# A written-out round loop, a block of values between two blocks of scores, and an earlier root on GpSimd

## What was changed

Three edits. The hardware loop is gone on all five engines: the rounds that were its body are written out as instructions. The values product, one step after both blocks of scores, becomes two steps: the first block of key rows (in the first layer, the whole) between the two blocks of scores, the second block where the product was. On GpSimd, the subtraction that gives the low part of x moves from the start of the period to behind the keys' mask (`align_split_low`, after `row_out`), and the low parts of the first encoding move from the end of the period to the next period, behind the root of the variance (`encode_first_low`, after `spread`); the root thus comes ahead of both.

```diff
-        def run_steps(fori, do):
+        def run_steps(do):
...
                 step("align_split", aligned)
                 step("scores_0", attend)
                 step("maxes_0", attend)
+                step("values_0", attend)
                 step("scores_1", attend)
                 step("spread", feed)
+                step("encode_first_low", project)
                 step("exps_0", attend)
-                step("values", attend)
+                step("values_1", attend)
                 step("maxes_1", attend)
                 step("exps_1", attend)
                 step("natural", project)
...
                 step("row", project)
                 step("keys_out", project)
                 step("row_out", project)
+                step("align_split_low", aligned)
                 step("feed", feed)
...
             rounds(0)
-            with fori(0, ROUNDS - 2) as it:
-                rounds(it + 1)
-            rounds(ROUNDS - 1)
+            for it in range(1, ROUNDS):
+                rounds(it)
             rounds(ROUNDS)
...
-            with sp.Fori(0, ROUNDS - 2) as it:
+            for it in range(ROUNDS - 2):
                 store(it, 1)
...
-            def values(u):
+            def values(u, b):
 
                 pe.wait_ge(row_rd, u.n + 1)
                 a_hi, a_lo = (ct_hi, ct_lo) if u.l == 0 else (enc_hi, enc_lo)
-                for b, (t, n) in enumerate(key_blocks(u.l)):
-                    out = bank2(BANK_V)[0:n, b, :]
...
+                t, n = key_blocks(u.l)[b]
+                out = bank2(BANK_V)[0:n, b, :]
+                for k in range(DT):
+                    three(out, a_hi[u.c][:, k, t:t + n], a_lo[u.c][:, k, t:t + n], w_hi[:, u.l, 2, k, :], w_lo[:, u.l, 2, k, :],
+                          k == 0, False)
+                mm = pe.matmul(out, ones_r[:, 0:n], bv_split[:, u.l, :], start=False, stop=True)
+                if b == len(key_blocks(u.l)) - 1:
+                    mm.then_inc(v_mm, 1)
+
+            def values_0(u):
+                values(u, 0)
+
+            def values_1(u):
+                if u.l > 0:
+                    values(u, 1)
...
         def _(pool):
-            def align_split(u):
+            def align_split_low(u):
                 pool.wait_ge(xhi_rd, u.b + 1)
                 pool.tensor_tensor(xt_lo[:], xt[u.c][:], xt_hi[:].bitcast(F32), ALU.subtract).then_inc(xlo_rd, 1)
...
-            def encode_first(u):
+            def encode_first_low(u):
+                if u.l > 0:
+                    return
                 for m in range(DT):
                     pool.wait_ge(x0hi_rd, u.b * DT + (m + 1))
                     pool.tensor_tensor(enc_lo[u.c][:, m, :], x0[u.c][:, m, :], enc_hi[u.c][:, m, :].bitcast(F32), ALU.subtract
```

More of the change, by code:

```diff
@@ L304, in run_steps @@
                 first = unit(0, 0, c)
-                for name in ("align_split", "align_scores", "align_probs", "align_turn", "align_out"):
+                for name in ("align_split", "align_split_low", "align_scores", "align_probs", "align_turn", "align_out"):
                     do(name, first)
@@ L549, in _ @@
             steps = dict(align_scores=align_scores, align_turn=align_turn, align_out=align_out,
-                         natural=natural, queries=queries, keys=keys, row=row, values=values,
+                         natural=natural, queries=queries, keys=keys, row=row, values_0=values_0, values_1=values_1,
                          scores_0=scores_0, scores_1=scores_1, mix=mix, norm=norm, feed=feed)
@@ L562, in do @@
                     steps[name](u)
-            run_steps(pe.Fori, do)
+            run_steps(do)
         @block.scalar
@@ L681, in _ @@
             act.wait_ge(const_rd, 4)
-            run_steps(act.Fori, do)
+            run_steps(do)
         @block.gpsimd
         def _(pool):
-            def align_split(u):
+            def align_split_low(u):
                 pool.wait_ge(xhi_rd, u.b + 1)
@@ L726, in _ @@
             pool.wait_ge(const_rd, 4)
-            steps = dict(align_split=align_split, align_out=align_out, encode_first=encode_first, row_out=row_out, spread=spread, encode=encode)
-            run_steps(pool.Fori, lambda name, u: steps[name](u) if name in steps else None)
+            steps = dict(align_split_low=align_split_low, align_out=align_out, encode_first_low=encode_first_low, row_out=row_out, spread=spread, encode=encode)
+            run_steps(lambda name, u: steps[name](u) if name in steps else None)
         @block.vector
@@ L877, in do @@
                     steps[name](u)
-            run_steps(dve.Fori, do)
+            run_steps(do)
 def columns_of(vectors):
```

## The computation

```python
def align(ctx, x):                                # once per batch
    attn = softmax(einsum('bsd,btd->bst', x, ctx))
    ti = einsum('bst,btd->bsd', attn, ctx)
    return tanh(concat([x, ti]) @ trans_W + trans_b) + x

def layer(q, k, v):                               # three times; k = v = ctx in the first, = q afterwards
    Q, K, V = relu(q @ Wq + bq), relu(k @ Wk + bk), relu(v @ Wv + bv)
    scores = Qh @ Kh.T / 8                        # per head; rows of k that sum to 0 are masked
    out = softmax(scores) @ Vh                    # times the mask of q's rows
    out = out + q
    enc = gamma * (out - mean) / (std + 1e-8) + beta      # std over the row
    return leaky_relu(enc @ Wff + bff, 0.2) + enc
```

## Where the time went without the edit

| what | before |
|---|---|
| time, median of 3 runs | 3155.09 us (3153.91 to 3161.59) |
| profiled execution: its time, its span | 3158.18 us, 3156.4 us |
| TensorE (PE): matmul busy, weight loads busy | 2866.0 us (91%), 2662.8 us (84%) |
| VectorE (DVE) busy | 2196.9 us (70%) |
| ScalarE (ACT) busy | 1931.2 us (61%) |
| GpSimd (POOL) busy | 1085.2 us (34%) |
| mean granted TensorE clock | 0.972 |
| instructions fetched (queues q8, q14) | 4.03 MB, 1.84 MB |
| chain that ended last | PE 65%, DVE 12%, issue 11%, POOL 8%, ACT 3% |

### Profiler output for the unedited kernel

One profiled execution on the slowest core, in us unless ns is written; L12 is line 12 of the kernel. 1 busy time (PEld: TensorE's weight loads), 2 busy tenths in 40 slices (PEclk: granted clock), 3 DMA queues, 4 the chain that ended last, 5 costly groups with the idle time before them and its releaser, 6 DMA issues.

```text
span 3156.4 us, 72886 instructions
## 1 busy us (share of the span) xinstructions
PE 2866.0 (91%) x23552; PEld 2662.8 (84%) x23552; DVE 2196.9 (70%) x8029; ACT 1931.2 (61%) x5889; POOL 1085.2 (34%) x1540
## 2 busy tenths in 40 slices
PE   4999999999989899999999898999999898999985
PEld 4889888888888888888888898888888888888875
DVE  4777676776767676777767676767767676767763
ACT  3666566665666666666656665666656666666652
POOL 2333333333333333333333333333333333333321
PEclk9999999999999999999999999999999999999996
DMA  2000000000000000000000000000000000000000
GB/s 78 7 27 2 28 6 24 14 15 20 10 23 7 28 6 24 9 21 17 12 23 7 28 2 28 6 24 12 18 18 12 23 7 28 6 24 8 10 11 4
DMA packets 62586, 53.55 MB, mean 17 GB/s; under 512 B 20450, under 2 KB 62114, under 8 KB 62116
## 3 DMA queue, kind: packets, MB, share of 16 engines
q1 hardware_dynamic: 62116, 47.69, 5.1%
HBM read 30.89 MB, written 16.78 MB: 15 GB/s over the span
## 4 chain that ended last, share of the span: by engine, by line
PE 65%; DVE 12%; issue 11%; POOL 8%; ACT 3%; DMA 0%; SPq 0%; POOLq 0%; ACTq 0%; DVEq 0%
PE ps L530 14%; PE ps L375 11%; PE ps L376 9%; PE ps L377 9%; PE ps L514 7%; PE ps L495 7%; PE ps L540 3%; DVE res L832 2%; PE ps L438 2%; DVE ln_lo L861 1%; POOL xt_lo L688 1%; POOL std L710 1%; DVE bn L809 1%; PE ps L487 1%; DVE ff L866 1%
## 5 line engine op out<-in xcount | busy, mean ns | idle before, releaser
L645 ACT ACTIVATE prob<-ps,nmax 128x256 f32<-128x256 f32 (+1 forms) x1536 | 523.9, 428 | 505.1 <-DVE nmax L799 504.8
L799 DVE TENSOR_REDUCE nmax<-ps 128x2 f32<-128x512 f32 (+1 forms) x768 | 397.6, 559 | 72.4 <-PE ps L495 70.0
L805 DVE COPY prob_t<-ps 128x512 f32<-128x512 f32 (+1 forms) x384 | 230.9, 601 | 129.7 <-PE ps L514 127.6
L514 PE MATMUL ps<-ident,prob 128*128 128x128 f32 (+1 forms) x2560 | 311.7, 273 | 0.0
L658 ACT ACTIVATE ln_t<-ps,cols 128x256 f32<-128x256 f32 x384 | 196.1, 561 | 151.9 <-PE ps L540 151.9
L514 PEld LDWEIGHTS ps<-ident,prob 128*128 128x128 f32 (+1 forms) x2560 | 286.7, 142 | 0.0
L710 POOL TENSOR_TENSOR std<-var,half 128x2 f32<-128x2 f32 x192 | 134.6, 701 | 430.0 <-DVE var L813 429.9
L375 PE MATMUL ps<-ln_hi,w_hi 128*128 128x256 f32 x768 | 238.2, 310 | 38.4 <-DVE ln_lo L861 38.4
L789 DVE TENSOR_SCALAR none_keep<-any_keep 128x1 f32<-128x1 f32 x192 | 29.6, 154 | 282.8 <-ACT keep_row L630 282.8
L706 POOL TENSOR_TENSOR kt_a<-kt_raw,keep_row 128x77 f32<-128x77 f32 (+1 forms) x132 | 76.8, 604 | 428.7 <-ACT keep_row L630 428.7
L665 ACT ACTIVATE ff<-ps,cols 128x256 f32<-128x256 f32 x384 | 161.2, 471 | 93.9 <-PE ps L377 93.9
(11 more groups left out here) (246 smaller groups left out, 9200.1 us busy)
## 6 DMA issues: line engine op xcount, KB each, us to landing
out_t<-final SPq DMA_DIRECT2D x64, 256.0 KB, 2.2
xt_a<-in_x_t SPq DMA_DIRECT2D x22, 256.0 KB
xt_b<-in_x_t SPq DMA_DIRECT2D x21, 256.0 KB
xt_c<-in_x_t SPq DMA_DIRECT2D x21, 256.0 KB
prob_t<-in_w_qkvf SPq DMA_DIRECT2D x6, 512.0 KB, 4.2
ct_a<-in_ctx_t SPq DMA_DIRECT2D x22, 77.0 KB
cn_a<-in_ctx_n SPq DMA_DIRECT2D x22, 77.0 KB
ct_b<-in_ctx_t SPq DMA_DIRECT2D x21, 77.0 KB
```

Of the source, the lines that this page charges most:

```text
L514: mm = pe.transpose(bank2(j)[0:n, b, s * P:(s + 1) * P], prob[:, s, j, t:t + n], ident[:])
L645: act.activation(prob[:, s, j, 0:n], bank2(2 * s + j // 2)[:, j % 2, 0:n], ACT.Exp, bias=nmax[:, s, j:j + 1]).then_inc(p_rd, 1)
L799: dve.tensor_reduce(nmax[:, s, 2 * pair:2 * pair + 2], bank2(2 * s + pair)[:, :, 0:n], AX.X, ALU.max, negate=True).then_inc(max_rd, 1)
L805: dve.tensor_copy(prob_t[0:n, j, 0:nb, :], bank2(j)[0:n, 0:nb, :]).then_inc(ptd_rd, 1)
```

## Expected

TensorE, busy 91% of the span, was taken to set the pace, so the edits gain what they remove from its waits: loop 45 + values 46 + root 36 = 127 us, giving 3028 us, range 2998 to 3072.

## On the chip

New time over old: 1.0168, so slower.

The changed kernel takes 3208.53 us (median of four runs, 3206.30 to 3216.19) against 3155.88 us for the kernel before in the same session. The ratio is 1.0168, 95% interval 1.0146 to 1.0190: slower by 1.7%.

A forecast was written before the change was run, and what follows sets the result against it.

The forecast's parts named there:

- the third term, the root: TensorE's transposes of normed rows wait 68.8 us for the root; its earlier place on GpSimd gains 1.7 us x 21 = 36 us.
- The loop: Back edges of the hardware loop: about 2.47 us each, 18 or 19 edges, so writing out the rounds gains 45 us.
- The danger that was named for the other side: Straight code fetched late: a 1.68 us stand in some 192 periods, costing 290 us, about 3320 us; chance of slower 0.04.
- The block of values: Values between the score blocks fill TensorE's wait for the residual: some 130 waits, 0.36 us counted per wait, gain 46 us.

## Review

### Why the prediction was wrong

The forecast was 3028 us, 127 us faster; measured were 3208.5 us, 53 us slower. The main cause is the move of the first encoding's low parts on GpSimd to behind the root. GpSimd works in order, the root waits for the variance, and that waits for the residual of another unit; so three times in a round TensorE, at the product that makes the queries, stood idle for these low parts, 118.8 us in all against 16.7 us before. Undoing this move alone takes the changed kernel from 3208.53 to 3075.01 us, and making it alone on the kernel before takes that from 3157.7 to 3299.24 us.

**The step that failed** is the third term, the root, for the two moves on GpSimd: two waits of 1.15 us freed in a round, "less some 0.6 us where encoding's low parts now come behind the root and the queries wait for them", 36 us gained. Both moves together cost 136.0 us (3072.49 us with both undone, 3208.53 us with both made). The 0.6 us became 102.1 us of new waits, 4.9 us a round. It fits one period, the third of a round, where x itself comes late and the root is ready at about the same time, so that the low parts come 0.7 us later. In the first two periods the low parts were made at the turn of the period and held nobody up. The second one in the kernel before, on GpSimd:

```profile
1482.62 1.41 POOL L698 TENSOR_TENSOR enc_lo_b<-x_b,enc_hi_b 128x256 fp32r<-128x256 f32 x2
...
1487.42 0.70 POOL L710 TENSOR_TENSOR std<-var,half 128x2 f32<-128x2 f32 x1 [2.17 <-DVE var L813]
```

The queries begin at 1488.20 there, and `enc_lo_b` is done at 1484.03, ahead of the wait for the variance. The move hung these low parts on a chain that they had nothing to do with. Each of the three low parts of a round had to be asked for what would stand in front of it; the price fits one of them.

The freed wait was real but worth nothing. TensorE's transposes of the normed rows wait 15.1 us for the root instead of 68.8 us, but part of that only moved: the queries run ahead of the transposes, and with the encoding's low parts put back at the end of the period the transposes wait 40.2 us. With both subtractions put back they wait 88.2 us, so the moved low part of x alone took off 48 us of waiting, and the kernel was no faster for it.

**The clock** was not in the sum at all. TensorE ran at the full clock ahead of the 3.02 us wait and at 0.50 (1.2 GHz) for 5.24 us behind it, where a matmul of 0.28 us took 0.41 us; over the whole period the granted clock is 0.83. Matmuls put into the waits, which make no low part come earlier, gave back 51.5 us. The Trainium skill, "TensorE: Matmul & The Clock Gate", section "Loop structure matters more than you think", says that the loop nest decides whether the matmuls stay warm, and that a long DMA wait between them makes the next one run cold. Here the wait is for GpSimd and not for a DMA, and the trace agrees: 0.83 with a 3.02 us wait, 1.00 with that wait filled.

**The low part of x**, which the second move puts behind the keys' mask, was taken to be free. With the encoding's low parts put back, making this move or not changed the time by 2.5 us, less than the runs' scatter: the root comes earlier, but the subtraction runs beside VectorE's leaky relu, two operations that then take 1.82 us instead of 0.76 us, and TensorE waits up to 1.7 us for the align stage's probabilities behind them. In the trace of the changed kernel the 79 operations of the leaky relu that overlap the subtraction take 757 ns in the mean and the other 305 take 419 ns; with the subtraction alone put back at the start of the period none overlaps, and all 384 take 419 ns in the mean. That the overlap slows them is shown by this; by what mechanism is not. The Trainium skill, "GPSIMD Engine Reference", section "8. Key points", says that GpSimd shares its SBUF interfaces with VectorE and that instructions with two SBUF inputs contend; the slowed operation has two, and the trace agrees with 1.82 us.

**The loop** was right in its mechanism and sized too small: 45 us forecast, 18 or 19 back edges of 2.47 us each; 56.9 us measured with the rounds written out alone, 3.2 us for each of 18. The 2.47 us hold the stand of 1.68 us and the slower period right behind it. In the rounds' means these two come to 2.6 us, and the next three periods, which the term left out, to 0.6 us. The danger that was named for the other side, instructions of a straight program fetched late, did not occur: that program is faster by 1.8%.

**The block of values**, moved between the two blocks of scores to fill TensorE's wait for the residual, was right in its mechanism and sized too large: 46 us forecast, 28.3 us measured (3100.82 us with the rounds written out, 3072.49 us with the values as well). The gap of 0.54 us ahead of the second block of scores is gone, and steady periods went from 15.26 to 14.84 us. But the fifth period of a round, which had no such gap, grew from 14.45 to 14.84 us, and the transposes, reached earlier, wait 88.2 us instead of 70.1 us for the root.

The pieces add up, loop, values, low part of x and low parts of the encoding in this order: 3157.7 - 56.9 - 28.3 + 2.5 + 133.5 = 3208.5 us, by construction of the chain of runs. The encoding's move alone on the kernel before cost 141.6 us, so the last term doesn't hang on the others.

### What to carry to other kernels

When a step is moved on an engine that works in order, list for every instance of it what will stand in front of it and what that waits for; one instance that comes out well says little about the others. A step that needs nothing from a chain should not be put behind one that waits for it. Price a new wait of TensorE with the clock of the matmuls behind it: here the clock was 51.5 us of 133.5 us by the run that filled the wait.

### What the runs showed of the hardware

- A back edge of the loops on all engines cost more than its stand: 1.68 us idle, 2.47 us with the period behind it, 3.2 us by the run without loops.
- The kernel was faster with useless work in TensorE's waits than with TensorE idle: with 10, 24 and 11 added matmuls in the first three periods of a round 3157.06 us, without them 3208.53 us.
- A wait of 3.02 us in a dense stream of matmuls was followed by 5.24 us at a granted clock of 0.50.
- Two VectorE operations on 128 x 256 f32 took 1.82 us beside a GpSimd subtraction of 128 x 512, 0.76 us otherwise; the subtraction took 1.52 us instead of 1.28 us.
